# Count matrices of a graph kernel: one-hots of 16 steps at once in bf16, and spans of table words padded to 80 bytes

## The chip, the cores and the metric

The kernel runs on one core of one Trainium2 chip. The metric is the device time of one execution in microseconds, the median of several runs; lower is better. One further execution was recorded by the hardware profiler.

## The reference

Four graph layers are added to a residual stream x of 3125 nodes with 128 features each, over 100,000 edges (src, dst), sorted by dst. Two of the four use nothing of an edge but its two ends and sums over neighbours:

```python
def _L1_gnn_ref(x, src, dst):
    ...
    h = jax.ops.segment_sum(xs[s], d, num_segments=N)
    return h * norm_out[:, None]

def _L2_gnn_ref(embeddings, edge_index):
    ...
    out = jax.ops.segment_sum(msgs, col, num_segments=num_nodes)
    return out
...
x = x + _L1_gnn_ref(h, src, dst)
...
x = x + _L2_gnn_ref(h, edge_index)
```

A sum over neighbours is a product with the matrix whose entry (s, d) counts the edges from s to d. The kernel builds these counts once and uses them for both layers. The other two layers, a relational one with 32 edge types and a transformer convolution of two levels with batch norm, are not touched.

## The kernel before

Nodes are cut into 25 tiles of 128 (NT), so the count matrix is 625 blocks of 128 by 128, one for each pair of tiles. Edges have been sorted by block (`bucket_steps`) and stand in steps of up to 128 edges that lie in one block; a step that is not full is padded with numbers that match no node. There are 1408 steps, cut into 88 **spans** of 16 (SPAN).

`bucket_steps` writes two things to memory. `bk.local` holds for every edge the source and destination number inside its tile. `bk.table` holds WORDS integers for each span (line 333, `SPAN + 2`, so 18): 16 places, which say into which of 16 blocks in PSUM each step adds; one word that says where the last block of the previous span lies, since it may go on into this one; and the column where the span's blocks go in the big matrix (lines 806 to 812).

`pair_counts` (from line 856) is the stage that the change touches. Its set-up block loads `bucket_local` and the table (SyncE, lines 877 and 878), and VectorE writes a bf16 row of numbers 0 to 127, `iota_half` (line 883). Then one loop over the 88 spans, written out in full on each engine, runs with two buffers (b = n % 2):

- VectorE, `onehots` (lines 898 to 905): for each of the 16 steps one `tensor_scalar` compares the iota row with the source number of each partition's edge (line 902) and one with the destination number (line 903). After every 4 steps (GS) it signals `onehot_ready`. It may run when span n-2 has been counted.
- PE, `count` (lines 914 to 929): loads 17 words of the table into registers (line 915), zeroes 16 blocks of PSUM by four matmuls of 512 columns (line 920), then does one matmul for each step, one-hots of the sources as weights against one-hots of the destinations, into the block that the register names (line 925). It waits for `onehot_ready` before steps 0, 4, 8 and 12. Last, it adds the block that goes on from the previous span (line 928), for which ScalarE must have evicted that span.
- ScalarE, `evict` (line 941): four copies of 128 by 512 f32 to `counts`, once PE has counted the span and the write that last used the buffer has landed.
- SyncE, `keep` (lines 952 to 959): loads the span's column from the table, waits for the eviction and for the landing of the previous span's write, and writes 1 MB to `pair_matrices`. Spans overlap in memory, so writes go one after the other.

The next stage, `plain_layers`, reads the matrix back. Nothing of it overlaps the loop. The order on each engine is the order of the code; no planner moves anything.

Of the kernel before, what the change touches and what calls it, by code (L numbers as in the profile page):

```python
# [23 lines left out]
BF16 = mybir.dt.bfloat16  # L24
I32 = mybir.dt.int32
ALU = mybir.AluOpType
# [3 lines left out]
P = 128  # L30
# [299 lines left out]


SPAN = 16
WORDS = SPAN + 2


class Buckets:
# [384 lines left out]
def bucket_steps(net):  # L721
# [5 lines left out]
    with ExitStack() as sc:  # L727
# [23 lines left out]
        with nc.Block() as block:  # L751
# [16 lines left out]
            @block.vector  # L768
            def _(dve):
                link = net.dve.on(dve)  # L770
                for g in range(RG):
                    link(dve.tensor_scalar(step[:, g:g + 1], net.step_f[:, 0:1], float(g * P), None, ALU.add))
                dve.wait_ge(net.loaded.sem, net.loaded.after(16))
                for g in range(RG):
                    link(dve.tensor_scalar(below[:, g % 2, :], keys[:, :], step[:, g:g + 1], None, ALU.is_lt))
                    link(dve.tensor_reduce(chunk_f[:, g:g + 1], below[:, g % 2, :], AX, ALU.add))
                dve.tensor_copy(chunk_i[:, :], chunk_f[:, :]).then_inc(net.dve_done.sem, 1)
                link(dve.tensor_tensor(b_f[:, :], step[:, :], chunk_f[:, :], ALU.subtract))
                link(dve.tensor_scalar(b_f[:, :], b_f[:, :], float(bk.B - 1), None, ALU.min))
                link(dve.tensor_scalar(t_f[:, :], b_f[:, :], 41.0, None, ALU.mult))  # L780
                link(dve.tensor_copy(b_i[:, :], t_f[:, :]))
                link(dve.tensor_scalar(b_i[:, :], b_i[:, :], 10, None, ALU.logical_shift_right))
                link(dve.tensor_copy(t_f[:, :], b_i[:, :]))
                link(dve.scalar_tensor_tensor(out=u_f[:, :], in0=t_f[:, :], scalar=float(-bk.NT), in1=b_f[:, :],
                                              op0=ALU.mult, op1=ALU.add))
                dve.sem_inc(net.dve_done.sem, 1)
                link(dve.scalar_tensor_tensor(out=low[:, :], in0=t_f[:, :], scalar=32.0, in1=u_f[:, :],
                                              op0=ALU.mult, op1=ALU.add))
                link(dve.tensor_scalar(low[:, :], low[:, :], float(P * P), None, ALU.mult))
                link(dve.memset(prior[0:1, :], -1.0))  # L790
                dve.wait_ge(net.pe_done.sem, net.pe_done.after(1))
                dve.tensor_copy(pairs[:, :], ptu[0:RG, :]).then_inc(net.dve_done.sem, 1)
                dve.wait_ge(net.picked.sem, net.picked.after(16 * RG))
                link(dve.tensor_tensor(KR[:, :, :], KR[:, :, :], wide(low[:, :], 2, P), ALU.subtract))
                link(dve.tensor_scalar(m1[:, :, :], KR[:, :, :], 0.0, None, ALU.is_ge))
                link(dve.scalar_tensor_tensor(out=m1[:, :, :], in0=KR[:, :, :], scalar=float(P * P), in1=m1[:, :, :],
                                              op0=ALU.is_lt, op1=ALU.mult))
                link(dve.scalar_tensor_tensor(out=KR[:, :, :], in0=KR[:, :, :], scalar=1.0, in1=m1[:, :, :],
                                              op0=ALU.add, op1=ALU.mult))
                link(dve.tensor_scalar(k_i[:, :, :], KR[:, :, :], -1.0, None, ALU.add))  # L800
                link(dve.tensor_scalar(l_i[:, :, :], k_i[:, :, :], 7, None, ALU.arith_shift_right))
                dve.tensor_copy(loc[:, 0, :, :], l_i[:, :, :]).then_inc(net.dve_done.sem, 1)
                link(dve.tensor_scalar(k_i[:, :, :], k_i[:, :, :], P - 1, None, ALU.bitwise_and))
                dve.tensor_copy(loc[:, 1, :, :], k_i[:, :, :]).then_inc(net.dve_done.sem, 1)
                dve.wait_ge(net.loaded.sem, net.loaded.after(48))
                link(dve.tensor_scalar(words[:, 0:SPAN], here[:, :], here[:, 0:1], None, ALU.subtract))
                link(dve.tensor_tensor(same[:, :], here[:, 0:1], prior[:, SPAN - 1:SPAN], ALU.is_equal))
                link(dve.tensor_tensor(words[:, SPAN:SPAN + 1], prior[:, SPAN - 1:SPAN], prior[:, 0:1], ALU.subtract))
                link(dve.scalar_tensor_tensor(out=words[:, SPAN:SPAN + 1], in0=words[:, SPAN:SPAN + 1],
                                              scalar=float(-SPAN), in1=same[:, :], op0=ALU.add, op1=ALU.mult))  # L810
                link(dve.tensor_scalar(words[:, SPAN:SPAN + 1], words[:, SPAN:SPAN + 1], float(SPAN), None, ALU.add))
                link(dve.tensor_scalar(words[:, SPAN + 1:WORDS], here[:, 0:1], float(P), None, ALU.mult))
                dve.tensor_copy(words_i[:, :], words[:, :]).then_inc(net.dve_done.sem, 1)

            @block.gpsimd
# [40 lines left out]
def pair_counts(net):  # L856
# [5 lines left out]
    with ExitStack() as sc:  # L862
        local = net.sb(sc, "bucket_local", [P, 2, bk.S])
        table = net.sb(sc, "span_table_row", [1, bk.SPANS * WORDS], I32)
        iota = net.sb(sc, "iota_half", [P, P], BF16)
        zero = net.sb(sc, "zero_half", [P, 512], BF16)
        OHS = net.sb(sc, "onehot_src", [P, 2, SPAN, P], BF16)
        OHD = net.sb(sc, "onehot_dst", [P, 2, SPAN, P], BF16)
        AS = net.sb(sc, "counts", [P, 2, SPAN + 1, P])
        pC = net.ps(sc, "counts_ps", [P, 2, SPAN, P])  # L870
        net.loops += 1
# [2 lines left out]
        with nc.Block() as block:  # L874
            @block.sync
            def _(sp):
                sp.dma_start(local[:, :, :], bk.local.rearrange("k p s -> p k s")).then_inc(net.loaded.sem, 16)
                sp.dma_start(table[:, :], bk.table.rearrange("(a n) -> a n", a=1)).then_inc(net.loaded.sem, 16)
                sp.wait_ge(net.loaded.sem, net.loaded.after(32))

            @block.vector
            def _(dve):
                dve.tensor_copy(iota[:, :], net.iota[:, :]).then_inc(net.dve_done.sem, 1)
                for b in range(2):
                    dve.memset(AS[:, b, SPAN, :], 0.0).then_inc(net.dve_done.sem, 1)
                dve.memset(zero[:, :], 0.0).then_inc(net.dve_done.sem, 1)
                dve.wait_ge(net.dve_done.sem, net.dve_done.after(4))
        net.loaded.passed(32)
        net.dve_done.passed(4)

        def spans(body):
            for n in range(bk.SPANS):
# [2 lines left out]
        with nc.Block() as block:  # L895
            @block.vector
            def _(dve):
                def onehots(i, b, n):
                    dve.wait_ge(counted.sem, counted.after(n + 1))
                    for e in range(SPAN):  # L900
                        col = slice(n * SPAN + e, n * SPAN + e + 1)
                        dve.tensor_scalar(OHS[:, b, e, :], iota[:, :], local[:, 1, col], None, ALU.is_equal)  # L902
                        ins = dve.tensor_scalar(OHD[:, b, e, :], iota[:, :], local[:, 0, col], None, ALU.is_equal)  # L903
                        if e % GS == GS - 1:
                            ins.then_inc(onehot_ready.sem, 1)

                spans(onehots)

            @block.tensor
            def _(pe):  # L910
# [3 lines left out]
                def count(i, b, n):  # L914
                    pe.load(regs, table[0:1, n * WORDS:n * WORDS + SPAN + 1])
                    place = [pe.snap(r, min_val=0, max_val=SPAN - 1) for r in regs[0:SPAN]]
                    before = pe.snap(regs[SPAN], min_val=0, max_val=SPAN)
                    pe.wait_ge(evicted.sem, evicted.after(n + 1))
                    for q in range(SPAN // GS):
                        pe.matmul(pC[:, b, q * GS:(q + 1) * GS, :], zero[:, 0:P], zero[:, :], start=True, stop=False,  # L920
                                  skip_group_check=True)
                    for e in range(SPAN):
                        if e % GS == 0:
                            pe.wait_ge(onehot_ready.sem, onehot_ready.after(n * (SPAN // GS) + (e // GS + 1)))
                        pe.matmul(pC[:, b, bass.ds(place[e], 1), :], OHS[:, b, e, :], OHD[:, b, e, :], start=False,
                                  stop=False, skip_group_check=True)
                    pe.wait_ge(evicted.sem, evicted.after(n + 2))
                    pe.matmul(pC[:, b, 0, :], net.ident[:, :], AS[:, 1 - b, bass.ds(before, 1), :], start=False,  # L928
                              stop=True, skip_group_check=True).then_inc(counted.sem, 1)
# [1858 lines left out]
```

## Time and profile before

| | us |
|---|---|
| median of 3 runs | 5611.46 (5608.0 to 5619.65) |
| profiled execution | 5602.35 |
| its span, first to last instruction | 5600.5 |
| busy in the span: VectorE | 4021.2 (72%) |
| PE matmul | 3301.4 (59%) |
| GpSimd | 2479.7 (44%) |
| ScalarE | 2063.0 (37%) |

In the page of the profile, PE is the matmul part of TensorE and PEld its weight load, which overlap; PEq and PEldq are the queue that feeds it, where register instructions run. DVE is VectorE, ACT ScalarE, POOL GpSimd, SP SyncE. "Issue" as the end of a wait means that the engine waited for nothing else that the profile shows. L915 is line 915 of the kernel. The shares of busy time are means over many stages, each with its own limit; the loop of `pair_counts` is about a tenth of the span, and what bounds it is read from its own rows.

### The profile page before, as it was taken

How to read it: one execution, taken by the hardware profiler on the slowest of the kernel's cores; microseconds unless marked ns; L12 is line 12 of the kernel's file. 1: busy time of each engine (PE TensorE's matmuls, PEld its weight loads, DVE VectorE, ACT ScalarE, POOL GpSimd, SP SyncE). 2: the span in 40 equal slices, each digit the busy share in tenths (PEclk: the TensorE clock that was granted, in tenths of full speed). 3: DMA queues.
4: the chain of work that ended last, by engine and by line, in shares of the span. 5: the costliest groups of instructions: out<-in, count | busy, mean ns of one | idle time of the engine just before them, and what ended most of it. 6: DMA issues, size and time to landing. Idle time of an engine off the chain costs nothing. (4 is left out here: it accounts for less than half of the span.)

```text
span 5600.5 us, 81915 instructions
## 1 busy us (share of the span) xinstructions
PE 3301.4 (59%) x19921; PEld 2752.8 (49%) x19952; DVE 4021.2 (72%) x11972; ACT 2063.0 (37%) x5007; POOL 2479.7 (44%) x2471
## 2 busy tenths in 40 slices
PE   0883555555521872454599566666664566676763
PEld 0332545555521661333399456656553356565652
DVE  5774877777547778777533578778786578778786
ACT  0673444444420001333200145555552145555552
POOL 0003777777730000000000677777750677777750
PEclk6886666666655995777799677777776577777776
DMA  3694555555531651333476466666660566666661
GB/s 107 259 378 172 151 149 151 149 150 148 154 104 32 186 166 66 158 157 161 182 295 250 139 199 201 201 197 201 198 177 26 145 197 199 198 201 199 202 177 38
DMA packets 607880, 955.06 MB, mean 171 GB/s; under 512 B 66168, under 2 KB 403496, under 8 KB 589818
## 3 DMA queue, kind: packets, MB, share of 16 engines
q1 hardware_dynamic: 484370, 625.01, 33.3%
q0 software_dynamic: 118064, 322.86, 20.5%
q8 instruction: 175, 2.87, 0.2%
q10 hardware_dynamic: 5048, 2.49, 0.2%
q14 instruction: 223, 1.83, 0.1%
HBM read 576.77 MB, written 373.33 MB: 170 GB/s over the span
## 5 line engine op out<-in xcount | busy, mean ns | idle before, releaser
L1513 POOL DMA_INDIRECT k_rows<-kv_conv,src_i x1616 | 1627.0, 1007 | 2168.6 <-DVEq L2020 1676.9
L1513 POOL DMA_INDIRECT k_rows<-fused_table,pidx_i x808 | 817.9, 1012 | 283.0 <-issue 165.4
L2055 PE MATMUL pQX<-QX,onehotT 128*128 x3232 | 675.0, 373 | 433.9 <-DVE weight_terms L1917 327.8
L2055 PEld LDWEIGHTS pQX<-QX,onehotT 128*128 128x128 f32 x3232 | 586.8, 268 | 497.3 <-issue 496.0
L2070 PE MATMUL pA<-summands,onehot_sum 128*128 128x136 f32 x3040 | 619.0, 365 | 256.0 <-DVE more_sums L1953 228.6
L1685 PE MATMUL pQX<-QX,onehotT 128*128 x1616 | 447.9, 448 | 460.0 <-DVE rule_scores L1650 446.5
L2120 ACT ACTIVATE away<-iota,dloc 128x128 f32<-128x128 f32 x1616 | 515.9, 390 | 541.7 <-PE pA L2070 533.5
L2070 PEld LDWEIGHTS pA<-summands,onehot_sum 128*128 128x128 f32 x3040 | 539.3, 259 | 313.5 <-DVE summands L1961 160.7
L1916 DVE TENSOR_TENSOR products<-k_rows,pQX 128x512 f32<-128x512 f32 x404 | 275.4, 682 | 489.4 <-DMA k_rows<-kv_conv,src_i 484.8
L1685 PEld LDWEIGHTS pQX<-QX,onehotT 128*128 128x128 f32 x1616 | 372.8, 289 | 482.2 <-issue 482.2
L902 DVE TENSOR_SCALAR onehot_src<-iota_half,bucket_local 128x128 bf16<-128x128 bf16 x1408 | 352.0, 250 | 123.5 <-PE counts_ps L928 117.4
L2143 ACT CAST onehotT<-pT 128x512 f32<-128x512 bf16 x404 | 236.8, 586 | 505.4 <-PE pT L2047 499.9
L903 DVE TENSOR_SCALAR onehot_dst<-iota_half,bucket_local 128x128 bf16<-128x128 bf16 x1408 | 351.7, 250 | 0.0
L941 ACT COPY counts<-counts_ps 128x512 f32<-128x512 f32 x352 | 180.7, 599 | 433.1 <-PE counts_ps L928 433.1
L1645 DVE TENSOR_TENSOR products<-k_rows,pQX 128x512 f32<-128x512 f32 x202 | 138.8, 687 | 255.9 <-DMA k_rows<-fused_table,pidx_i 249.4
L920 PE MATMUL counts_ps<-zero_half 128*128 128x512 bf16 x322 | 127.4, 534 | 310.6 <-issue 250.5
L2124 ACT ACTIVATE onehot_sum<-away,ones 128x512 f32<-128x512 f32 x404 | 291.7, 722 | 13.1
L1726 ACT CAST onehotT<-pT 128x512 f32<-128x512 bf16 x202 | 118.3, 586 | 477.7 <-PE pT L1676 477.7
L1907 DVE TENSOR_TENSOR onehot<-iota,dloc 128x512 bf16<-128x512 f32 x408 | 278.8, 684 | 0.1
L1920 DVE TENSOR_REDUCE sums<-products 128x16 f32<-128x512 f32 x404 | 277.2, 686 | 0.0
L1961 DVE TENSOR_TENSOR summands<-v_rows_back,head_weights 128x512 f32<-128x512 f32 x404 | 276.7, 685 | 0.0
L2184 DVE TENSOR_SCALAR share_onehot<-iota,dloc,shares 128x128 f32<-128x128 f32 x808 | 224.5, 343 | 62.2 <-PE tile_sums L2208 59.0
(502 smaller groups left out, 6417.6 us busy)
## 6 DMA issues: line engine op xcount, KB each, us to landing
second_halves<-k_rows SPq DMA_DIRECT2D x606, 256.0 KB
v_rows_back<-second_halves SPq DMA_DIRECT2D x404, 256.0 KB, 4.0
fused_table<-fused_rows SPq DMA_DIRECT2D x200, 512.0 KB, 5.1
pair_matrices<-counts SPq DMA_DIRECT2D x88, 1024.0 KB, 4.3
pair_counts<-pair_matrices SPq DMA_DIRECT2D x50, 1600.0 KB, 6.2
rows<-second_halves SPq DMA_DIRECT2D x202, 256.0 KB, 2.7
k_rows<-kv_conv,src_i POOLq DMA_INDIRECT x1616
k_rows<-fused_table,pidx_i POOLq DMA_INDIRECT x808
```

The source lines that it names most:

```text
L902: dve.tensor_scalar(OHS[:, b, e, :], iota[:, :], local[:, 1, col], None, ALU.is_equal)
L903: ins = dve.tensor_scalar(OHD[:, b, e, :], iota[:, :], local[:, 0, col], None, ALU.is_equal)
L1513: pool.indirect_dma_start(out=slots[:, g, e, :], out_offset=None, in_=table, in_offset=bass.IndirectOffsetOnAxis(ap=indices[:, k:k + 1], a ...
L1685: ins = pe.matmul(pQX[:, e, 0:D + XC], OT[:, b, e, :], net.QX[:, bass.ds(t, 1), 0:D + XC], start=True, stop=True)
L1907: dve.tensor_tensor(OH[:, (n - 1) % NG, :, :], wide(net.iota[:, :], 1, GS), wide(net.dloc[:, cols], 2, P), ALU.is_equal).then_inc(onehot_r ...
L1916: made = own(dve.tensor_tensor(PR[:, :, :], K[:, g, :, 0:D], pQX[:, :, 0:D], ALU.mult))
L1920: made = own(dve.tensor_reduce(R1[:, :, :], PR[:, :, :].rearrange("p e (h c) -> p e h c", h=H), AX, ALU.add))
L1961: dve.tensor_tensor(M[:, b, :, 0:D].rearrange("p e (h c) -> p e h c", h=H), V[:, g, :, :].rearrange("p e (h c) -> p e h c", h=H), wide(sco ...
L2055: ins = pe.matmul(pQX[:, e, 0:D + H], OT[:, (n - 1) % 2, e, :], net.QX[:, bass.ds(t, 1), 0:D + H], start=True, stop=True)
L2070: ins = pe.matmul(products_of(m, e), OS[:, b, e, :], M[:, b, e, :], start=True, stop=True)
L2120: ins = act.activation(away[:, e, :], net.iota[:, :], ACT.Abs, scale=-1.0, bias=net.dloc[:, col:col + 1])
L2124: act.activation(OS[:, b, :, :], away[:, :, :], ACT.Relu, scale=-1.0, bias=net.ones[:, 0:1]).then_inc(sum_onehot.sem, 1)
```

## The change

The table of a span becomes 20 words (80 bytes) instead of 18 (72); the two extra words repeat the column and nobody reads them. In `pair_counts`, VectorE turns the local numbers into bf16 once, after they are loaded (new tile `local_half`), and the iota tile becomes 128 by 16, each number repeated 16 times. A span's one-hots are then two `tensor_tensor` comparisons over 2048 elements, one for the sources and one for the destinations; the second operand is the 16 local numbers of the span, read again for each of the 128 columns. In the one-hot tiles, the columns of the 16 steps are interleaved: the column of step e is every 16th element, and PE reads weights and moving data with that stride. PE waits once a span for `onehot_ready`. The matmuls, evictions and writes keep their number, size and order.

```diff
@@ -330,7 +330,7 @@
 SPAN = 16
-WORDS = SPAN + 2
+WORDS = SPAN + 4
@@ -809,7 +809,8 @@
-                link(dve.tensor_scalar(words[:, SPAN + 1:WORDS], here[:, 0:1], float(P), None, ALU.mult))
+                link(dve.tensor_scalar(words[:, SPAN + 1:WORDS], here[:, 0:1].to_broadcast([bk.SPANS, WORDS - SPAN - 1]),
+                                       float(P), None, ALU.mult))
@@ -862,10 +863,11 @@
-        iota = net.sb(sc, "iota_half", [P, P], BF16)
+        iota = net.sb(sc, "iota_half", [P, P, SPAN], BF16)
         zero = net.sb(sc, "zero_half", [P, 512], BF16)
-        OHS = net.sb(sc, "onehot_src", [P, 2, SPAN, P], BF16)
-        OHD = net.sb(sc, "onehot_dst", [P, 2, SPAN, P], BF16)
+        OHS = net.sb(sc, "onehot_src", [P, 2, P, SPAN], BF16)
+        OHD = net.sb(sc, "onehot_dst", [P, 2, P, SPAN], BF16)
+        places = net.sb(sc, "local_half", [P, 2, bk.S], BF16)
@@ -880,13 +882,15 @@
-                dve.tensor_copy(iota[:, :], net.iota[:, :]).then_inc(net.dve_done.sem, 1)
+                dve.tensor_copy(iota[:, :, :], wide(net.iota[:, :], 2, SPAN)).then_inc(net.dve_done.sem, 1)
...
-                dve.wait_ge(net.dve_done.sem, net.dve_done.after(4))
+                dve.wait_ge(net.loaded.sem, net.loaded.after(32))
+                dve.tensor_copy(places[:, :, :], local[:, :, :]).then_inc(net.dve_done.sem, 1)
+                dve.wait_ge(net.dve_done.sem, net.dve_done.after(5))
@@ -897,12 +901,10 @@
-                    for e in range(SPAN):
-                        col = slice(n * SPAN + e, n * SPAN + e + 1)
-                        dve.tensor_scalar(OHS[:, b, e, :], iota[:, :], local[:, 1, col], None, ALU.is_equal)
-                        ins = dve.tensor_scalar(OHD[:, b, e, :], iota[:, :], local[:, 0, col], None, ALU.is_equal)
-                        if e % GS == GS - 1:
-                            ins.then_inc(onehot_ready.sem, 1)
+                    cols = slice(n * SPAN, (n + 1) * SPAN)
+                    dve.tensor_tensor(OHS[:, b, :, :], iota[:, :, :], wide(places[:, 1, cols], 1, P), ALU.is_equal)
+                    dve.tensor_tensor(OHD[:, b, :, :], iota[:, :, :], wide(places[:, 0, cols], 1, P), ALU.is_equal
+                                      ).then_inc(onehot_ready.sem, 1)
@@ -919,10 +921,9 @@
+                    pe.wait_ge(onehot_ready.sem, onehot_ready.after(n + 1))
                     for e in range(SPAN):
-                        if e % GS == 0:
-                            pe.wait_ge(onehot_ready.sem, onehot_ready.after(n * (SPAN // GS) + (e // GS + 1)))
-                        pe.matmul(pC[:, b, bass.ds(place[e], 1), :], OHS[:, b, e, :], OHD[:, b, e, :], start=False,
+                        pe.matmul(pC[:, b, bass.ds(place[e], 1), :], OHS[:, b, :, e], OHD[:, b, :, e], start=False,
                                   stop=False, skip_group_check=True)
```

VectorE's instructions where the set-up block ends and the loop begins, before; the name in brackets is the semaphore that an instruction waits for, and loop6 is this loop:

```order
L883 CAST iota_half<-iota 128x128
L885 MEMSET counts 128x128 x2
L886 MEMSET zero_half 128x256
L874 UNCONDITIONAL_BRANCH [waits dve_done]
L896 UNCONDITIONAL_BRANCH [waits barrier_Pool_Activation_PE_DVE_SP_release]
L902 TENSOR_SCALAR onehot_src<-iota_half,bucket_local 128x128 [waits loop6_counted]
L903 TENSOR_SCALAR onehot_dst<-iota_half,bucket_local 128x128
L902 TENSOR_SCALAR onehot_src<-iota_half,bucket_local 128x128
L903 TENSOR_SCALAR onehot_dst<-iota_half,bucket_local 128x128
```

The same place after the change:

```order
L885 CAST iota_half<-iota 128x2048
L887 MEMSET counts 128x128 x2
L888 MEMSET zero_half 128x256
L890 CAST local_half<-bucket_local 128x2816 [waits loaded]
L876 UNCONDITIONAL_BRANCH [waits dve_done]
L900 UNCONDITIONAL_BRANCH [waits barrier_Pool_Activation_PE_DVE_SP_release]
L905 TENSOR_TENSOR onehot_src<-iota_half,local_half 128x2048 [waits loop6_counted]
L906 TENSOR_TENSOR onehot_dst<-iota_half,local_half 128x2048
L905 TENSOR_TENSOR onehot_src<-iota_half,local_half 128x2048 [waits loop6_counted]
```

A span is 32 rows before and 2 now, and a cast that waits for the load of the local numbers has come in front of the barrier at which all engines enter the loop.

PE's instructions of one span from the second row on, before (ISA is a register step that sets the block's address):

```order
L916 ISA x2
L920 MATMUL counts_ps<-zero_half 128x512 [waits loop6_evicted]
L920 MATMUL counts_ps<-zero_half 128x512 x3
L925 ISA [waits loop6_onehot_ready]
L925 MATMUL counts_ps<-onehot_dst,onehot_src 128x128
L925 ISA
L925 MATMUL counts_ps<-onehot_dst,onehot_src 128x128
L925 ISA
L925 MATMUL counts_ps<-onehot_dst,onehot_src 128x128
L925 ISA
L925 MATMUL counts_ps<-onehot_dst,onehot_src 128x128
L925 ISA [waits loop6_onehot_ready]
```

And after the change:

```order
L918 ISA x2
L922 MATMUL counts_ps<-zero_half 128x512 [waits loop6_evicted]
L922 MATMUL counts_ps<-zero_half 128x512 x3
L926 ISA [waits loop6_onehot_ready]
L926 MATMUL counts_ps<-onehot_dst,onehot_src 128x128
L926 ISA
L926 MATMUL counts_ps<-onehot_dst,onehot_src 128x128
L926 ISA
L926 MATMUL counts_ps<-onehot_dst,onehot_src 128x128
L926 ISA
L926 MATMUL counts_ps<-onehot_dst,onehot_src 128x128
L926 ISA
```

The rows are the same one for one; of the four waits for one-hots the first is left, and it now stands for all 16 steps.

## Rows read from the trace of the kernel before

**Rows 1.** Source view of L958 (min/median/max ns, first and last start us).

```profile
L958 SPq DMA_DIRECT2D pair_matrices<-counts x88: 332/332/370, 2191.2 to 2773.3; - x88
```

**Rows 2.** Timeline, VectorE, first span (start us, us, engine, line).

```profile
2182.26 0.25 DVE L902 TENSOR_SCALAR onehot_src<-iota_half,bucket_local 128x128 bf16<-128x128 bf16 x1 [6.03 <-PEq L912]
2182.42 0.25 DVE L903 TENSOR_SCALAR onehot_dst<-iota_half,bucket_local 128x128 bf16<-128x128 bf16 x1
```

**Rows 3.** Waits, 2182 to 2775 us (total us, times, longest us).

```profile
DVE onehot_src L902 <- PE counts_ps L928: 117.4, 42, 4.5
PEld counts_ps L920 <- issue: 352.1, 209, 12.0
```

**Rows 4.** Source views of L915: all 88, then single ones; L958 once.

```profile
L915 PEldq TENSOR_LOAD <-span_table_row x88: 1351/3036/7405, 2182.3 to 2759.0; - x88
...
L915 PEldq TENSOR_LOAD <-span_table_row x1: 1373/1373/1373, 2182.3 to 2182.3; - x1
...
L915 PEldq TENSOR_LOAD <-span_table_row x1: 4436/4436/4436, 2188.2 to 2188.2; - x1
...
L915 PEldq TENSOR_LOAD <-span_table_row x1: 5760/5760/5760, 2399.2 to 2399.2; - x1
...
L915 PEldq TENSOR_LOAD <-span_table_row x1: 1357/1357/1357, 2407.9 to 2407.9; - x1
...
L915 PEldq TENSOR_LOAD <-span_table_row x1: 7202/7202/7202, 2412.0 to 2412.0; - x1
...
L958 SPq DMA_DIRECT2D pair_matrices<-counts x1: 333/333/333, 2378.7 to 2378.7; - x1
...
L915 PEldq TENSOR_LOAD <-span_table_row x1: 1637/1637/1637, 2381.4 to 2381.4; - x1
```

**Rows 5.** Source views of two other loads: L954 one word, L1547 four.

```profile
L954 SPq TENSOR_LOAD <-span_table_row x88: 262/269/480, 2182.2 to 2762.7; - x88
...
L1547 PEldq TENSOR_LOAD <-tile_t x808: 327/333/917, 519.4 to 5426.0; - x162
```

**Rows 6.** L958 and DMA views: writes at 2404.3 and 2426.1; whole stage's fetches.

```profile
L958 SPq ALU_OP  x1: 33/33/33, 2404.1 to 2404.1; - x1
L958 SPq DMA_DIRECT2D pair_matrices<-counts x1: 333/333/333, 2404.3 to 2404.3; - x1
...
pair_matrices<-counts SPq DMA_DIRECT2D x1, 1024.0 KB, 3.9
...
q8 instruction: 1, 0.02, 1.6%
...
pair_matrices<-counts SPq DMA_DIRECT2D x1, 1024.0 KB, 5.5
...
q8 instruction: 22, 0.36, 0.3%
q14 instruction: 30, 0.25, 0.2%
```

**Rows 7.** VectorE on f32: source view of L416; lines view of L2714.

```profile
L416 DVE TENSOR_TENSOR sort_keys<-bucket_keys x70: 676/684/725, 534.0 to 1408.7; 128x512 f32<-128x512 f32 x70
...
L2714 DVE TENSOR_TENSOR acc<-acc,gate 128x3200 f32<-128x3200 f32 x2 | 7.0, 3493 | 0.1
```

**Rows 8.** Timeline of PE, two spans; last, windows view (PEclk: granted clock).

```profile
2407.16 1.91 PE L925 MATMUL counts_ps<-onehot_dst,onehot_src 128*128 128x128 bf16 x16
2408.87 0.74 PE L928 MATMUL counts_ps<-counts,ident 128*128 x2
2409.79 1.40 PE L920 MATMUL counts_ps<-zero_half 128*128 128x512 bf16 x4 [0.18 <-issue]
2411.03 1.06 PE L925 MATMUL counts_ps<-onehot_dst,onehot_src 128*128 128x128 bf16 x16
2411.98 0.48 PE L928 MATMUL counts_ps<-counts,ident 128*128 x2
...
2200.00:2780.00 580.00, 275.93 (x1845) 186.91 (x1872) 443.92 (x2708) 176.62 (x344) 0.00 (x0) 0.73 0.39 159
```

More of the change, by code:

```diff
@@ L886, in _ @@
                 dve.memset(zero[:, :], 0.0).then_inc(net.dve_done.sem, 1)
-                dve.wait_ge(net.dve_done.sem, net.dve_done.after(4))
+                dve.wait_ge(net.loaded.sem, net.loaded.after(32))
+                dve.tensor_copy(places[:, :, :], local[:, :, :]).then_inc(net.dve_done.sem, 1)
+                dve.wait_ge(net.dve_done.sem, net.dve_done.after(5))
         net.loaded.passed(32)
-        net.dve_done.passed(4)
+        net.dve_done.passed(5)
         def spans(body):
```

## The prediction

> **What bounds the kernel now.** The change touches one stage, `pair_counts`, so the profile is read there: from 2182 us, where its loop begins, to 2777 us. I read four views in this order: the waits, then the source view of the register load, the timeline of two spans, and the DMA view. A span is 16 steps; there are 88. The first write to pair_matrices is issued at 2191.2 us and the last, the 88th, at 2773.3 us [rows 1], so a span takes 582.1 / 87 = 6.69 us.
>
> VectorE looks like the bound, since its one-hots fill most of the stage. It is not. Its instructions start 0.16 us apart [rows 2], although each is recorded at 250 ns, so 32 of them are 5.2 us, less than 6.69. It waits 117.4 us for PE [rows 3]. PE waits for nothing but "issue", 352.1 us at L920 [rows 3]. "Issue" means that PE's own sequencer had not handed out the next instruction, and the instruction in front of L920 is the register load L915. That load reads 17 words of the table and takes 1351 ns at best, 7405 at worst [rows 4]. Single loads show a pattern: span 0 takes 1373, span 1 takes 4436, and later 5760, 1357, 7202 in a row [rows 4]. So it goes on, even spans short and odd ones long, 44 of each: the long ones reach from the 4436 of span 1 to the 7405, and the median of all 88, 3036 [rows 4], lies in the gap between the two kinds.
>
> What separates them is the address. A span has 18 words, 72 bytes, so odd spans begin 8 bytes past a multiple of 16. A different reading is contention: most short loads fell where no transfer was under way. But the load at 2381.4 ran inside the write that began at 2378.7 and took 1637 [rows 4], so a transfer adds 0.28 us, not 5. The size fits too: one word costs SyncE 269 ns, four words cost PE 333 [rows 5]. Five accesses of 16 bytes at 0.27 are 1.36; 17 accesses of one word at 0.27 to 0.43 are 4.6 to 7.3.
>
> PE's sequencer then explains the period. From the start of the short load at 2407.9 to that of the next at 2412.0 is 4.1 us, of which 2.7 is not the load; from the long one at 2399.2 to 2407.9 is 8.7, of which 2.9 is not [rows 4]. With the long ones at the mean of 5.76 and 7.20, two spans are 2.7 + 1.4 + 2.9 + 6.5 = 13.5, against 2 x 6.69 = 13.4.
>
> **The change part by part.**
>
> Padding to 20 words. Every span begins at a multiple of 16 bytes, so I cost all 88 loads as the short kind, 1.36, or 1.64 when a write is under way. PE's sequencer then needs 2.7 + 1.36 to 1.64 = 4.1 to 4.3 us a span. Bounds: no gain at all (below), and the full 6.69 - 4.1 = 2.6 us a span. What is late next is the write of 1 MB. SyncE starts one only when the one before has landed. An undisturbed one takes 3.9 us [rows 6]. The turnaround, from the first register instruction after the wait to the next DMA, is 2404.3 - 2404.1 = 0.2 [rows 6]. A write that shares its time with a fetch of instructions takes longer: 5.5 us with one on queue 8 [rows 6]. The stage has 22 fetches on queue 8 and 30 on queue 14 [rows 6]. I take queue 8 for PE's instructions, whose number stays, and queue 14 for VectorE's, which fall from 32 a span to 2, so those 30 nearly vanish. The write chain is then (66 x 3.9 + 22 x 5.5) / 88 = 4.3, plus 0.2 of turnaround: 4.5 us. PE at 4.3 is a little faster, and two buffers let it make up for a long write. I take 4.5 us a span.
>
> One-hots. 32 instructions at 0.163 us are replaced by two over 2048 elements. No row shows VectorE with two bf16 inputs. For f32, 512 elements take 684 ns and 3200 take 3493 [rows 7], so 1.045 ns an element and 0.15 fixed. At that rate one is 2.29 us, a span 4.6; at two elements a cycle one is 1.22, a span 2.4. I take the second, since the bf16 one-hots of 128 elements take 250 ns [rows 2] where the f32 rate and a scalar operand would need more. VectorE works one span ahead, so up to 4.5 us a span costs nothing: the cover is the write chain. At the slower rate a span would take 4.6 to 4.7, which is 9 to 17 us more in all.
>
> One wait per span for PE instead of four. PE now needs all 16 pairs before its first matmul. The one-hots of span n begin when span n-2 is counted; PE starts them some 5 us later, after span n-1's matmuls, its load and the four zero matmuls. So it costs nothing there. In span 0 VectorE needs 2.4 us, and PE is busy with its load (1.4) and four zero matmuls (1.1 to 1.9, below): nothing either, and some 2 us once at the slower rate.
>
> Column stride of 32 bytes for PE's reads. No row of the trace shows PE reading so. Today 16 matmuls of 128 columns take 1.91 us at the low of the two clock levels (1.2 GHz) and 1.06 at the high one (2.4) [rows 8]. The four zero matmuls have as many columns, so as long (1.40 in a span where the clock rose [rows 8]), and the last pair takes 0.74 or 0.48 [rows 8]. That is 4.6 us at the low level, less what overlaps, and 2.6 at the high one, so PE's array hardly limits a span of 4.5. I take zero, because VectorE's exchanges, whose strides vary, take 676 to 725 ns in all their forms [rows 7]; that is another engine, so the upper end stays open: a matmul of 2 or 4 times its time (rivals B and C).
>
> Start of the stage. The wide iota is cast in at most 2.3 us while the stage waits 6 us for its table (VectorE idles 6.03 there [rows 2]): hidden. The cast of 2816 local numbers waits for that load, so it is exposed: 2816 x 1.045 + 0.15 = 3.1 us, or 1.6 at half of that per element. I take 2.
>
> Sum: 87 x (6.69 - 4.5) = 190.5, less 2 = 188.5 us. The profiled execution took 5602.35 (span 5600.5), so it would take 5413.9. The three runs have a median of 5611.46, 9.1 above it, so the median would be 5423.
>
> **The rivals.**
>
> A, padding does nothing. If each register costs the same wherever it lies and odd spans are slow for another reason (their place in the two-span cycle), loads stay, VectorE's part only shortens work that already waited, and the 2 us of the start remain: 5613. The short load inside a write [rows 4] and the regularity from span 0 on speak against it.
> The Trainium skill ("Runtime: NRT & Kernel Launch", Instruction fetch mechanics) has a register load cost about 200 ns a register even in bulk. By that, 17 registers are 3.4 us for every span and the padding brings nothing. The trace disagrees on both sides: 1.36 us is 80 ns a register, 7.2 is 420.
>
> B, PE's strided reads cost double. At the low level 16 matmuls are then 3.8 us and the array needs 3.8 + 1.9 + 0.7 = 6.4 a span; at the high one 2.1 + 1.1 + 0.5 = 3.7, below the write chain's 4.5. The granted clock of the stage is 0.73 [rows 8], half-way between the levels 0.5 and 1, so about (6.4 + 4.5) / 2 = 5.45: 87 x 1.24 = 108, less 2: 5505. Against it: a PE with fewer gaps may be granted the high level more often.
> The Trainium skill ("SBUF — State Buffer", Door 1) says memory has 16-byte lines and an access that crosses to a new line pays, with 8 bf16 as the free stride. Here every column is 16 bf16 away, so each would pay; it gives no price.
>
> C, the other side: strided reads cost four times. The array needs 7.6 + 1.9 + 0.7 = 10.2 us a span at the low level and 4.2 + 1.1 + 0.5 = 5.8 at the high one; the mean of 8.0 is 1.3 above today's 6.69, 114 us more and 2 for the start: 5727. At the low level it is slower than today from (6.69 - 2.6) / 16 = 0.25 us a matmul, against 0.12 now.
>
> D, everything fits: PE's sequencer at 4.1 is the bound. 87 x 2.6 = 226 less 2: 5387.
>
> **How the numbers follow.** Forecast, 4.35 to 4.8 us a span (5400 to 5450): 0.64. D and below 5400: 0.08. B and its milder forms, 5450 to 5510: 0.16. A: 0.06. C: 0.06. Range 5385 to 5510, which leaves out A, C and little of D. A measurement of this kernel can tell 0.2%, 11 us. Faster by more: 0.88; within: 0.06; slower: 0.06.
>
> **What would show it.** Right: all 88 register loads between 1.3 and 1.7 us, "issue" in front of L922 gone down by over 200 us, writes 4.4 to 4.6 apart and started by the landing of the one before, queue 14's fetches down to a few. Two one-hot instructions of 1.2 us. Wrong: odd loads still above 4 (A); 16 one-hot matmuls that take more than 1.91 us, with ScalarE waiting on PE (B, C); one-hots of 2.3 us with PE waiting for them. The rest of the program has the same instructions and should keep its times.

## The result

The change makes the kernel faster, by less than forecast: 5534.0 us as the median of four runs (5529.3 to 5536.2) against 5609.7 (5602.5 to 5619.7) for the kernel before, a ratio of 0.9863 with a 95% interval of 0.9846 to 0.988. That is 76 us instead of the forecast 188, and 24 us above the upper end of the range. The profiled execution took 5533.7, with a span of 5531.9.

Source views of the changed kernel, whole stage: register loads, one-hots, the cast of the local numbers and the writes (min/median/max ns, first and last start). They answer to [rows 1, 2, 4].

```profile
L917 PEldq TENSOR_LOAD <-span_table_row x88: 1367/2194/2302, 2192.3 to 2689.9; - x88
...
L905 DVE TENSOR_TENSOR onehot_src<-iota_half,local_half x88: 1220/1226/1227, 2192.2 to 2687.7; 128x2048 bf16<-128x2048 bf16 x88
...
L906 DVE TENSOR_TENSOR onehot_dst<-iota_half,local_half x88: 1216/1218/1222, 2193.4 to 2688.8; 128x2048 bf16<-128x2048 bf16 x88
...
L890 DVE CAST local_half<-bucket_local x1: 1626/1626/1626, 2190.0 to 2190.0; 128x2816 bf16<-128x2816 f32 x1
...
L959 SPq DMA_DIRECT2D pair_matrices<-counts x88: 332/332/369, 2202.5 to 2700.9; - x88
...
DMA to landing us min/median/max: 3.8/3.8/5.5
```

The loads of the long kind are gone: the longest is 2302 ns, before it was 7405. But the median is 2194, not 1.36 to 1.64 us. The writes run from 2202.5 to 2700.9, so a span takes 498.4 / 87 = 5.73 us, not 4.5, down from 6.69.

Waits of the changed kernel between 2200 and 2720 us, PE, VectorE, ScalarE, then SyncE. They answer to [rows 3].

```profile
ACT counts L942 <- PE counts_ps L929: 352.5, 88, 33.0
DVE onehot_src L905 <- PE counts_ps L929: 290.1, 86, 3.6
PEld counts_ps L926 <- issue: 41.1, 154, 0.3
PEld counts_ps L922 <- issue: 37.9, 140, 0.3
...
SPq L958 <- DMA pair_matrices<-counts: 285.6, 87, 4.8
SPq L959 <- ACT counts L942: 144.8, 87, 9.6
```

"Issue" in front of the zero matmuls fell from 352.1 us in 209 waits to 37.9 in 140, the longest 0.3. VectorE waits for PE, ScalarE waits for PE, SyncE waits in part for ScalarE. So neither the sequencer nor VectorE is late: it is PE's array. Its timeline shows why (start us, us, line; L922 the zero matmuls, L926 the one-hots, L929 the last pair), in two pieces; behind it stands the row of the windows view (PE, PEld, DVE, ACT, POOL busy, then the granted clock). They answer to [rows 8].

```profile
2205.85 1.03 PE L922 MATMUL counts_ps<-zero_half 128*128 128x512 bf16 x4
2206.71 4.00 PE L926 MATMUL counts_ps<-onehot_dst,onehot_src 128*128 128x128 bf16 x16
2210.53 0.60 PE L929 MATMUL counts_ps<-counts,ident 128*128 x2
...
2307.83 1.91 PE L922 MATMUL counts_ps<-zero_half 128*128 128x512 bf16 x4
2309.54 4.02 PE L926 MATMUL counts_ps<-onehot_dst,onehot_src 128*128 128x128 bf16 x16
2313.38 0.61 PE L929 MATMUL counts_ps<-counts,ident 128*128 x2
2313.78 1.91 PE L922 MATMUL counts_ps<-zero_half 128*128 128x512 bf16 x4
...
2205.00:2700.00 495.00, 493.62 (x1898) 287.37 (x1896) 200.69 (x170) 178.13 (x347) 0.00 (x0) 0.70 0.45 184
```

PE is busy 493.6 of 495 us. Sixteen one-hot matmuls now start 0.24 us apart and take 4.0 us, where they took 1.91 at the low clock level (1.2 GHz) and 1.06 at the high one (2.4) [rows 8]. And the clock has no say in it any more: behind zero matmuls of 1.91 us (low level) they take 4.02, behind zero matmuls of 1.03 us (high level), with a granted clock of 0.96 from 2206.71 to 2210.53, 4.00. A whole span at the low level is 2313.78 - 2307.83 = 5.95 us, all of it the array.

The stage explains the result: the loop gained 582.1 - 498.4 = 83.7 us, its start lost about 3 (below), which leaves 81, and the medians differ by 75.7; the other 5 us aren't placed. The profiled execution of before lies 7.4 below the median of its four runs, so the difference of the two profiled ones (5602.4 - 5533.7 = 68.7) is short by about as much. In the trace of before the stage also begins some 8 us earlier (its iota is cast at 2175.4, against 2183.6), behind code that the change doesn't touch but for one instruction.

### The profile page after: what moved, and what is told of

The parts are those of the page before. It is cut to its first block and busy times, and to the rows that moved or that the text cites. A ratio compares the mean times of both kernels' runs of the same rounds, so it can differ in the third digit from the quotient of the medians.

```text
span 5531.9 us, 79306 instructions
## 1 busy us (share of the span) xinstructions
PE 3537.1 (64%) x19951; PEld 2863.7 (52%) x19952; DVE 3771.3 (68%) x9333; ACT 2062.5 (37%) x5007; POOL 2486.0 (45%) x2471
## 5 line engine op out<-in xcount | busy, mean ns | idle before, releaser
L926 PE MATMUL counts_ps<-onehot_dst,onehot_src 128*128 128x128 bf16 x1408 | 352.6, 421 | 0.0
L905 DVE TENSOR_TENSOR onehot_src<-iota_half,local_half 128x2048 bf16<-128x2048 bf16 x88 | 107.8, 1225 | 290.8 <-PE counts_ps L929 290.1
L926 PEld LDWEIGHTS counts_ps<-onehot_dst,onehot_src 128*128 128x128 bf16 x1408 | 211.4, 150 | 154.8 <-issue 41.6
L1714 ACT ACTIVATE away<-iota,slo 128x128 f32<-128x128 f32 x812 | 259.1, 393 | 27.3 <-PEq L639 27.3
```

The source lines that it names most:

```text
L926: pe.matmul(pC[:, b, bass.ds(place[e], 1), :], OHS[:, b, :, e], OHD[:, b, :, e], start=False, stop=False, skip_group_check=True)
L1714: ins = act.activation(away[:, b, e, :], net.iota[:, :], ACT.Abs, scale=-1.0, bias=net.slo[:, col:col + 1])
```

## The experiments

Two things differ from the forecast: the array is slow, and the loads are longer than costed. Theory S: the stride of the reads costs array time, and it costs the same at both clock levels. Theory L: a write under way lengthens the register load, and without the stride PE's sequencer would be the bound again, above the 4.5 us that I took for the write chain.

**The change in halves.** One kernel is the kernel before with the padding alone, the other the changed kernel without it.

```diff
 # padding alone: before, and
-WORDS = SPAN + 2
+WORDS = SPAN + 4
-    link(dve.tensor_scalar(words[:, SPAN + 1:WORDS], here[:, 0:1], float(P), None, ALU.mult))
+    link(dve.tensor_scalar(words[:, SPAN + 1:WORDS], here[:, 0:1].to_broadcast([bk.SPANS, WORDS - SPAN - 1]),
+                           float(P), None, ALU.mult))
 # one-hots alone: after, and
-WORDS = SPAN + 4
+WORDS = SPAN + 2
```

> The kernel before with spans of 20 words; one-hots as they were, 32 instructions a span. If the address of a span decides how long its register load takes, all 88 loads are 1.3 to 1.7 us, PE's sequencer needs 4.1 to 4.3 us a span, and VectorE's one-hots at 5.2 us become the bound: 5.3 us a span, 87 x (6.69 - 5.3) = 121 us less than before, about 5490. If the loads are slow for another reason, odd ones stay above 4 us and the time stays at 5610.

> The changed kernel with spans of 18 words again. If the padding is what shortened the loads, odd spans load for 4 to 7 us again; the sequencer's 13.2 us for two spans bind as before, and the 0.24 us a matmul add to it where the array no longer hides under the loads: 6.7 to 7.3 us a span, 5610 to 5665. If the new one-hots were what shortened the stage, the time stays near 5534.

The padding alone gives 5483.6 us, ratio 0.9767 (0.9751 to 0.9783), more than the whole change. The one-hots alone give 5668.0, ratio 1.0097 (1.008 to 1.0114): slower than before, and a little beyond what I expected. The halves add up, -132 and +52 is -80, against -76 for both, but that is partly chance: in each of the three kernels something else sets the span (below). Source views of the register load and of the writes, of the first and then of the second:

```profile
L916 PEldq TENSOR_LOAD <-span_table_row x88: 1363/2207/2978, 2189.1 to 2642.7; - x88
...
L959 SPq DMA_DIRECT2D pair_matrices<-counts x88: 332/332/369, 2197.9 to 2651.4; - x88
```

```profile
L917 PEldq TENSOR_LOAD <-span_table_row x88: 1356/3348/5835, 2187.3 to 2817.2; - x88
...
L959 SPq DMA_DIRECT2D pair_matrices<-counts x88: 332/332/370, 2197.5 to 2831.7; - x88
```

That is 453.5 / 87 = 5.21 us a span with the padding, and 634.2 / 87 = 7.29 without it under the new one-hots. With only the table's layout differing, the second kernel has loads up to 5835 and the changed one none over 2302: the long kind is the address's doing, as the forecast had it.

The first expectation was right in the time and in what binds, and wrong in the loads. They are 2.2 us in the median, not 1.3 to 1.7. What binds is VectorE: no wait of it stands in the trace between 2200 and 2640 us, and 32 x 0.163 = 5.2 us is the span. In the second kernel the strided matmuls no longer hide beside the loads: the loads are 3.64 us in the mean, and 3.63 more pass from the end of one load to the start of the next, where it was 2.86 in the kernel before.

**How many steps are interleaved.** The same instructions, with the one-hots of 8, 4, 2 or 1 steps interleaved instead of 16, so that columns are 16, 8, 4 or 2 bytes apart (KS is the number for the weights, KD for the moving operand). The padding stays.

```diff
-        iota = net.sb(sc, "iota_half", [P, P, SPAN], BF16)
+        KS, KD = 2, 2
+        iotas = {k: net.sb(sc, f"iota_half{k}", [P, P, k], BF16) for k in sorted({KS, KD})}
...
-        OHS = net.sb(sc, "onehot_src", [P, 2, P, SPAN], BF16)
-        OHD = net.sb(sc, "onehot_dst", [P, 2, P, SPAN], BF16)
+        OHS = net.sb(sc, "onehot_src", [P, 2, SPAN // KS, P, KS], BF16)
+        OHD = net.sb(sc, "onehot_dst", [P, 2, SPAN // KD, P, KD], BF16)
...
-                        pe.matmul(pC[:, b, bass.ds(place[e], 1), :], OHS[:, b, :, e], OHD[:, b, :, e], start=False,
+                        pe.matmul(pC[:, b, bass.ds(place[e], 1), :], OHS[:, b, e // KS, :, e % KS],
+                                  OHD[:, b, e // KD, :, e % KD], start=False,
                                   stop=False, skip_group_check=True)
```

> The changed kernel with the columns of 8 steps interleaved instead of 16: PE reads every 8th element, 16 bytes apart. If a read is dear because each column lies in another piece of 16 bytes, a matmul still takes 0.24 us and the time stays at 5534. If the price grows with the distance, it falls to about half of the extra, 0.15 us, PE's array needs some 4.3 us and the time is 5430 to 5450. If the matmuls are slow because VectorE writes beside them and not because of the stride, nothing changes.

> The changed kernel with the columns of 2 steps interleaved: PE reads every 2nd element, 4 bytes apart, and VectorE's comparisons have still runs of two bf16. If the stride is what makes matmuls slow, they are back at 0.056 to 0.107 us, one-hots stay at 1.22 us if a run of two is enough for them, and the write chain or PE's sequencer binds at 4.3 to 4.5 us a span: 5534 - 87 x (5.73 - 4.45) = 5423. If VectorE's bf16 comparison falls back to one element a cycle, 2.29 us each, the span is 4.6 to 4.8 and the time 5435 to 5455. If the slow matmuls come from something else than the stride, 5534.

> Columns of 4 steps interleaved, 8 bytes apart. With 2 (4 bytes) a matmul cost what it costs without a stride, with 8 and 16 (16 and 32 bytes) 0.23 to 0.24 us. If the price is paid for each new piece of 16 bytes, two columns lie in one here and a matmul takes about 0.12 us: near the low clock's 0.107, so the kernel is as fast as with 2, 5477. If the price is paid for anything beyond 4 bytes, it is 0.23 and the time 5523.

> The changed kernel with no interleaving: every step's columns are contiguous as before, and VectorE's comparison reads each local number 128 times in a row. If the interleaving is what lets VectorE take two elements a cycle, a comparison takes 2.29 us instead of 1.22, 4.6 us a span, which still hides behind PE's sequencer at 5.1: 5470 to 5485. If the repeated element does not matter to VectorE, 1.22 and the same time; then the interleaving bought nothing. If VectorE's slower one-hots show in the time, 5490 or more.

| steps interleaved | bytes between columns | us, ratio to before (interval) | us a span | start to start of one-hot matmuls, low and high level | one-hot instruction, ns |
|---|---|---|---|---|---|
| 16 (the change) | 32 | 5534.0, 0.9863 (0.9846 to 0.988) | 5.73 | 0.24, 0.24 | 1225 |
| 8 | 16 | 5523.8, 0.9842 (0.9826 to 0.9859) | 5.61 | 0.23, 0.23 | |
| 4 | 8 | 5496.8, 0.9789 (0.9773 to 0.9806) | 5.27 | 0.117, 0.117 | |
| 2 | 4 | 5477.1, 0.9754 (0.9738 to 0.9771) | 5.13 | 0.107, 0.057 | 1225 |
| 1 | 2 | 5485.4, 0.9768 (0.9752 to 0.9784) | 5.11 | 0.107, 0.056 | 2288 |

Timeline of PE with four steps interleaved: zero matmuls at the low level (1.89 for four) and at the high one (0.81 for three), and the one-hot matmuls behind each:

```profile
2399.59 1.89 PE L925 MATMUL counts_ps<-zero_half 128*128 128x512 bf16 x4 [2.77 <-ACT counts L946]
2401.27 2.07 PE L929 MATMUL counts_ps<-onehot_dst,onehot_src 128*128 128x128 bf16 x16
2403.16 0.40 PE L933 MATMUL counts_ps<-counts,ident 128*128 x2
2404.32 0.81 PE L925 MATMUL counts_ps<-zero_half 128*128 128x512 bf16 x3 [0.76 <-issue]
2404.97 2.05 PE L929 MATMUL counts_ps<-onehot_dst,onehot_src 128*128 128x128 bf16 x16
```

Theory S holds, and the sizes follow one figure. 128 columns lie in 128 pieces of 16 bytes when they are 16 or 32 bytes apart, in 64 at 8 bytes and in 32 at 4. At 1.82 ns a piece that is 0.233, 0.117 and 0.058 us: the first two are what is measured at either level, and the third is hidden at the low level and at the high one hardly more than the 0.056 that a matmul without interleaving takes there. The figure is fitted to these rows, not read from one; the 0.24 of the change itself is some 0.007 above it (next group). In the last two rows the high level's figure is the median: there some matmuls start 0.12 to 0.13 us apart, the pace at which the sequencer's register steps hand them out (0.124 apart).

The Trainium skill ("SBUF — State Buffer", Door 1) has 16-byte lines, an access that crosses to a new one pays, and two hits a line keep full bandwidth, so that bf16 could stride by 8 for free. Prices of 8, 16 and 32 bytes fit such lines; the free stride does not show. Columns 4 elements apart, two hits a line, already cost twice the time of packed ones at the high level, and 8 elements cost four times as much.

VectorE needs the pairs, though: with one step at a time its inner element stays the same and an instruction takes 2288 ns, with two steps 1225, the same as with 16. Two elements side by side innermost are enough; more interleaving buys VectorE nothing. (With one step the local number is repeated and the innermost axis is also one element long; no run separates the two.) In the kernel's time even the pairs don't show: 5485.4 and 5477.1 us have overlapping intervals, since 4.6 us of one-hots still hide behind a span of 5.1.

My expectation for two steps missed: it had the write chain or the sequencer at 4.3 to 4.5 us a span, and 5.13 is 0.6 more. That is what the last runs are about. The one for eight steps named 5534 and got 5523.8, with the 0.23 us a matmul as expected.

The expectation for four steps had the matmul right (0.117 for 0.12) and the time wrong: 5496.8 us and not 5477. The array isn't the cause. From the end of one load to the start of the next are 2.86 us in the mean, as with two steps; the loads are 2.40 us in the mean instead of 2.27, and that is the 0.14 us a span. Why they are longer there stays open.

**Weights or moving operand.** Each matmul reads one-hots twice, as weights (onehot_src) and as moving operand (onehot_dst). Here only one of them is interleaved by 16, the other not at all; the diffs are to the kernel with two steps.

```diff
 # weights alone
-        KS, KD = 2, 2
+        KS, KD = 16, 1
 # moving operand alone
-        KS, KD = 2, 2
+        KS, KD = 1, 16
```

> Only the one-hots that PE loads as weights are interleaved by 16; the moving ones are contiguous. If the moving read pays for the stride, a matmul is back at 0.06 to 0.11 us and the time near 5480. If the weight load pays, it stays at 0.24 and 5534. If each pays a part, between them.

> Only the moving one-hots are interleaved by 16, the weights are contiguous: the mirror of the run before. If the moving read pays, 0.24 us a matmul and 5534; if the weights pay, 0.06 to 0.11 and near 5480.

One run each: 5481.8 and 5531.4 us. Timeline of PE, the first with strided weights, the second with a strided moving operand:

```profile
2399.72 0.59 PE L925 MATMUL counts_ps<-zero_half 128*128 128x512 bf16 x2
2400.15 1.59 PE L929 MATMUL counts_ps<-onehot_dst,onehot_src 128*128 128x128 bf16 x16
```

```profile
2401.59 0.81 PE L925 MATMUL counts_ps<-zero_half 128*128 128x512 bf16 x3
2402.24 3.87 PE L929 MATMUL counts_ps<-onehot_dst,onehot_src 128*128 128x128 bf16 x16
2405.93 0.61 PE L933 MATMUL counts_ps<-counts,ident 128*128 x2
2406.49 1.89 PE L925 MATMUL counts_ps<-zero_half 128*128 128x512 bf16 x4
2408.17 3.90 PE L929 MATMUL counts_ps<-onehot_dst,onehot_src 128*128 128x128 bf16 x16
```

The moving operand carries nearly the whole price: 3.87 and 3.90 us for sixteen, again at both levels, 0.232 us a matmul. Strided weights by themselves take 1.59 us for sixteen at the high level. That is to be held against the kernel without interleaving, not against the 1.06 of [rows 8], for there too the sequencer's register steps pace the matmuls. Its timeline:

```profile
2397.73 0.81 PE L925 MATMUL counts_ps<-zero_half 128*128 128x512 bf16 x3 [1.01 <-issue]
2398.38 1.56 PE L929 MATMUL counts_ps<-onehot_dst,onehot_src 128*128 128x128 bf16 x16
```

Where both are strided, as in the change, a matmul takes 0.240 us instead of 0.232. Sixteen times 0.008 is 0.13 us a span, about what lies between the change's 5.73 and the 5.61 of the strided moving operand alone.

**What lengthens the loads.** In the kernel with two steps interleaved the array is no longer late, and the sequencer can be read by itself. Source views, single register loads (L920) and the writes (L963) before each:

```profile
L963 SPq DMA_DIRECT2D pair_matrices<-counts x1: 333/333/333, 2398.6 to 2398.6; - x1
...
L920 PEldq TENSOR_LOAD <-span_table_row x1: 2922/2922/2922, 2399.4 to 2399.4; - x1
...
L963 SPq DMA_DIRECT2D pair_matrices<-counts x1: 332/332/332, 2402.7 to 2402.7; - x1
...
L920 PEldq TENSOR_LOAD <-span_table_row x1: 1638/1638/1638, 2405.2 to 2405.2; - x1
...
L963 SPq DMA_DIRECT2D pair_matrices<-counts x1: 332/332/332, 2408.8 to 2408.8; - x1
...
L920 PEldq TENSOR_LOAD <-span_table_row x1: 2800/2800/2800, 2409.8 to 2409.8; - x1
...
L963 SPq DMA_DIRECT2D pair_matrices<-counts x1: 333/333/333, 2412.9 to 2412.9; - x1
...
L920 PEldq TENSOR_LOAD <-span_table_row x1: 1731/1731/1731, 2415.3 to 2415.3; - x1
```

A load that begins 0.8 to 1.0 us after a write's issue takes 2.8 to 2.9 us; one that begins 2.4 to 2.5 after takes 1.64 to 1.73. The load of [rows 4] from which the forecast took its 1.64 began 2.7 us after its write and ran in that write's last 1.6 us: it had sampled the cheap end. From load to load is 5.8, 4.6 and 5.5 us, and less the load itself 2.9, 3.0 and 2.7. In the mean of all spans the sequencer takes 2.86 us besides the load, the same as in the kernel before, and 2.86 + 2.27 (the mean of the 88 loads) = 5.13 is the period.

One trap in the timeline of the same stretch:

```profile
2402.84 1.88 PE L925 MATMUL counts_ps<-zero_half 128*128 128x512 bf16 x4 [2.95 <-ACT counts L946]
```

The gap of 2.95 us is put down to ScalarE, for which L925 waits. The load at 2399.4 ran until 2402.3, through most of that gap, and the wait stands behind the load. From the last register step in front of the wait to the first one behind it are 0.23 us in the mean of the 88 spans and 0.22 at least: the sequencer hardly stood there. The label names the semaphore that the instruction asks for, not what was late.

To test theory L, each span writes only the matrices of its first 8 steps:

```diff
...
-                    sp.dma_start(bk.pairs[:, bass.ds(col, SPAN * P)].rearrange("p (e q) -> p e q", q=P),
-                                 AS[:, b, 0:SPAN, :]).then_inc(kept[b].sem, 16)
+                    sp.dma_start(bk.pairs[:, bass.ds(col, SPAN // 2 * P)].rearrange("p (e q) -> p e q", q=P),
+                                 AS[:, b, 0:SPAN // 2, :]).then_inc(kept[b].sem, 16)
```

> The kernel with steps interleaved by two, but each span writes the matrices of its first 8 steps only, half of the bytes, so the output is not the reference's; pair_matrices is cleared once before the stage's loop, which adds some 80 to 100 us there and tells nothing. Read within the loop. Theory, a transfer under way lengthens PE's register load: a write lasts about 2 us of a span instead of 3.9, the loads fall from a mean of 2.27 to 1.6 to 1.8 us, and the period from 5.13 to 4.5 to 4.7 us. Rival, the loads are at 2.2 for a reason of the kernel's own rhythm (what PE or VectorE do beside them): mean 2.2 to 2.3, period 5.1.

Source view of the load, first with whole writes, then with halves; behind the second the writes' source view:

```profile
L920 PEldq TENSOR_LOAD <-span_table_row x88: 1362/2333/3091, 2194.3 to 2640.8; - x88
```

```profile
L927 PEldq TENSOR_LOAD <-span_table_row x88: 1356/1624/2240, 2291.2 to 2687.6; - x88
...
L970 SPq DMA_DIRECT2D pair_matrices<-counts x88: 332/332/354, 2299.4 to 2695.6; - x88
```

The median load falls from 2333 to 1624 ns, the mean from 2.27 to 1.70, and the period from 5.13 to 396.2 / 87 = 4.55 us: by 0.58, where the loads lost 0.57. A halved write lands in 2.6 us in the median, not the 2 that I expected. Theory L holds on both counts: the write lengthens the load, and the load is on the path, with nothing behind it down to 4.55 in this kernel.

**A faster version.** Two steps interleaved, and the place of the previous span's last pair put at word 0, where each span had a 0: the load is 16 words and step 0 needs no register.

```diff
+                link(dve.tensor_copy(words[:, 0:1], words[:, SPAN:SPAN + 1]))
...
-                    pe.load(regs, table[0:1, n * WORDS:n * WORDS + SPAN + 1])
-                    place = [pe.snap(r, min_val=0, max_val=SPAN - 1) for r in regs[0:SPAN]]
-                    before = pe.snap(regs[SPAN], min_val=0, max_val=SPAN)
+                    pe.load(regs, table[0:1, n * WORDS:n * WORDS + SPAN])
+                    place = [0] + [pe.snap(r, min_val=0, max_val=SPAN - 1) for r in regs[1:SPAN]]
+                    before = pe.snap(regs[0], min_val=0, max_val=SPAN)
...
```

> The kernel with steps interleaved by two (5477, 5.13 us a span), with the table's words in another order: the place of the previous span's last pair stands at word 0, whose value was 0 in every span. The register load is 16 words instead of 17, and step 0 needs no register. Theory, PE's sequencer sets the period: the load falls by at least one of five parts, 2.27 to about 1.83 us, and one register instruction (0.1) goes, so a span takes about 4.55 to 4.7 us and the kernel 5425 to 5440. Rival, something that was nearly late (the write chain, 3.9 us and its turnaround, or ScalarE) holds it: 5460 to 5477. Second rival, a load under a write costs the same whatever its size: 0.1 us a span, 5468.

It is the fastest: 5446.8 us, ratio 0.9687 (0.9656 to 0.9718). Source view of its load:

```profile
L921 PEldq TENSOR_LOAD <-span_table_row x88: 1102/2116/2986, 2198.0 to 2620.7; - x88
```

The shortest load fell from 1362 to 1102 ns, so the 17th word cost 0.26 by itself, about a fifth of 1.36, as a further piece of 16 bytes would. But the mean fell by 0.13 only (2.27 to 2.14). With one register step fewer the sequencer's time besides the load fell by 0.14 (2.86 to 2.71), and the period is 4.88 us. My expectation of 4.55 to 4.7 was too good, the second rival too small. Its six runs spread from 5415 to 5472, more than any other kernel's here. The trace is of one of the slower (5464.9), so what the fast ones do differently stays open; loads that meet the writes at another point would be enough, but that is argued, not shown. The span of 4.88 us is less than the 5.2 that VectorE's old one-hots need: here the new ones pay.

## Why the prediction was wrong

- **Column stride: wrong, half of the miss.** This is the step "I take zero", argued from VectorE's exchanges. It measured 0.24 us a matmul instead of 0.06 to 0.12. Against two steps interleaved it is 5.73 - 5.13 = 0.60 us a span, 52 us. Another engine's indifference to strides said nothing about PE's. Without the stride the measured time is 5477, inside the range, so this step alone put the time outside it.
- **Rival B: the right mechanism, mis-sized.** It gave 5505. It halved the strided matmuls at the high level as it did the packed ones; strided they take 4.0 us at both. So B's factor of two holds at the low level (0.24 for 0.107) and rival C's of four at the high one (0.24 for 0.056). The array then needs 5.95 at the low level, less than the 6.4 computed, but 5.1 at the high one (2210.53 - 2205.85, and 0.4 to the next span) and not 3.7: the zero matmuls fall by half, the sixteen one-hots do not. And the hope that a steadier PE would be granted the high level more often did not come true: 0.70 against 0.73 before.
- **Loads: the kind right, the size wrong, the other half of the miss.** All 88 are of the short kind, and rival A is out. But "1.36, or 1.64 when a write is under way" was one sample from the end of a write. With a write under way for most of a span the mean is 2.2 to 2.4. The 2.7 besides the load was one pair of loads as well; the mean is 2.86. The sequencer needs 5.1 us, not 4.1 to 4.3: the difference to the forecast 4.5 is 0.63 a span, 55 us. In the changed kernel itself these loads cost nothing, since the array's 5.73 covers them; they are why taking the stride away gives 5.13 and not 4.5. "So a transfer adds 0.28 us, not 5" is the sentence that failed; it answered a question on the kinds and was then used as a price.
- **The write chain as next bound: not reached, and too dear by 0.3.** Queue 14's fetches fell from 30 to 10 and queue 8's stay 22, as forecast. The writes take 3.8 us in the median and 3.99 in the mean, where the sum had 4.3: its 5.5 for a write with a fetch beside it was one sample. But PE never came down to 4.5, and with half of each write the period was 4.55 with the sequencer still setting it.
- **One-hots: right.** 1225 and 1219 ns against 1.22. VectorE waits 290 us for PE, so its whole saving lies beside PE's work. It is worth little at this point: the padding alone, with the old one-hots, is within 6.5 us of two steps interleaved with it. Only below a span of 5.2 us does it count, as in the fastest version.
- **One wait instead of four: right.** No wait of PE for VectorE stands among those of the changed kernel.
- **Start of the stage: right in size.** The cast of the local numbers took 1.63 us and is exposed. From the first register load to the first write are 2202.5 - 2192.3 = 10.2 us against 2191.2 - 2182.3 = 8.9 [rows 1, 4]; the first span's strided matmuls take 2.1 us more than packed ones at the low level (4.0 for 1.9), which would cover the 1.3, but nothing was run for it. Together 3, where 2 were taken.

An estimate with the measured prices, in the form that rival B has: 0.6 x 5.95 + 0.4 x 5.1 = 5.61 us a span at a granted clock of 0.70, and 87 x (6.69 - 5.61) - 3 = 91 us, against 76 measured. So the way from a span to the kernel's time held. What binds after the padding, and the two rates that decide it, did not.

## What to carry to other kernels

When a layout is changed to please one engine, cost the reads of every other engine that uses the tile, per 16 bytes touched, and pick the smallest interleaving that gives the first engine its rate: here 2 steps, not 16. Where an effect on the path rests on a single sample (a load "inside a write"), look at when in the disturbance it fell before using it as a price. And test a combined edit in halves: one half was worth 132 us, the other, by itself, lost 52.

## What the runs showed of the hardware

- TensorE reading a bf16 moving operand with its columns 4 bytes apart has its packed rate (0.057 and 0.107 us for 128 columns), 8 bytes apart 0.117, 16 or 32 bytes apart 0.23 to 0.24 at both clock levels. Strided weights cost next to nothing (1.59 us for sixteen against 1.56; beside a strided moving operand 0.008 a matmul).
- PE's register load of 17 words from a 16-byte boundary takes 1.36 us, of 16 words 1.10; 17 words from 8 bytes past a boundary take 4.4 to 7.4 in the kernel before. With 1 MB writes under way the load from a boundary grows to as much as 3.2; with half the bytes written the longest is 2.24.
- VectorE compares 2048 pairs of bf16 in 1225 ns where both inputs have at least two elements side by side innermost, and in 2288 where one input repeats a single element 128 times.
